# A sparse message passing stage with gathers: a new order of its 21 jobs, and a table for the points at which landed rows are used

## The chip, the core and the metric

The kernel runs on one core of one Trainium2 chip. The metric is the device time of one execution in microseconds. Three runs of the kernel before took 1090.53, 1090.66 and 1091.41 us, median 1090.66 us. Engines: PE is TensorE, DVE is VectorE, ACT is ScalarE, POOL is GpSimd, SP is SyncE, which here only issues transfers.

## The reference, cut to what matters

Four graph layers run one after the other on the same 2048 nodes with 128 features, each followed by a residual sum and a layer norm. The change touches the first layer alone:

```python
s = node_feats @ msg_w[:, :D].T                       # 2048 x 128
d = node_feats @ msg_w[:, D:].T                       # 2048 x 128
messages = gelu(s[:, None, :] + d[None, :, :] + msg_b)    # for every pair (i, j)
aggregated = einsum('ijd,ij->id', messages, adj)
combined = concatenate([node_feats, aggregated], axis=-1)
new_feats = combined @ upd_w.T + upd_b
h = gelu(new_feats) + node_feats
return layernorm(h) * ln_w + ln_b
```

`adj` is 2048 x 2048 and mostly zero: the chance of an edge falls with the square root of both node numbers, so that row 0 has many neighbours and row 2000 few. A message is needed only where adj is not zero. The kernel therefore finds the nonzero entries of each row, gathers the rows of d that belong to them, adds s, takes the GELU, and sums with the weights of adj. The later layers (a Chebyshev filter, a GRU and an attention) take the whole matrix.

## The kernel before

The rows of adj are cut into 16 tiles of 128 rows, tile 0 with the busiest rows. `JOBS` lists 21 jobs. A TILE job takes one tile and keeps its `BASE` strongest columns per row: 32 for tile 0, 14 for tile 1, 6 to 12 for the others. A SPLIT job takes the first 32 rows again, each cut into four pieces on four groups of partitions, with 28 slots. Rows of a tile with more neighbours than slots are written down by a small product on PE for their group of tiles (`GROUPS`), and a SPILL job handles the surplus of one group. Rows that fit nowhere are flagged and done densely at the end of the stage.

Each slot is one gather: `indirect_dma_start` on POOL (line 435) takes 128 rows of d, one per partition, by an index column. There are 216 of them. They are bundled in 60 units of two to four gathers (`SIZES`), and the landing place `gath` is a ring of four units (`RING`). What happens to a unit:

- POOL issues its gathers. Unit u needs the index column of its job (`s_ext`) and the sum of unit u - 4 (`s_unit`), since it takes the same place in the ring.
- DVE adds s (`feed_unit`, line 986), after waiting for the landing.
- ACT makes the diagonal matrices with the weights (line 1527) and the GELU (line 1532).
- PE multiplies and sums (lines 585, 587 and 590). The last unit of a job is followed by a copy to the result on ACT (line 1536).

The order of the work is written out by hand on every engine as a loop over steps n, one per job. In step n, DVE runs `extract(n)`: the eight largest entries of each segment (line 1012), their positions (line 1018), sorting rounds (lines 1031 and 1033), the index column (line 1039; 1036 for the SPLIT job, 1100 for a SPILL job), and one instruction per slot that picks the weight (line 1045). It must place the surplus rows of the tile before (lines 1080 to 1084), which needs a product of PE. Between these parts stand calls of `feed()`. In a SPILL job `copy_record` (lines 1100 to 1106) stands in place of `extract`. ACT counts the nonzeros of the tile (lines 1492 and 1494), copies the turned tile that PE has made (line 1508) and then handles units. PE turns the tile (line 533), sums units and records the surplus (line 564). SP loads the tile after next (lines 333 and 347) when PE, ACT and the index column of the tile that has the place are done with it.

Before, the units that DVE, ACT and PE handle in step n are always all units of job n - 2, one per call of `feed()` and the rest at the end of the step. With the split job, the sum is held in one bank for tile 0 and the split job together (`SUMS`, `ENDS_SUM`).

After the 21 steps, DVE works out the list of flagged rows (lines 1167 to 1178), makes one-hot matrices for them (`pick_hot`, line 1186), PE turns them to row numbers (line 625), and POOL gathers these rows of adj (line 447); the dense batch starts when ACT makes `adj_parts` from them (line 1562). The rest of the kernel is not touched by the change.

## Time and profile before

| what | value |
| --- | --- |
| median of three runs | 1090.66 us |
| the profiled execution, whole time | 1091.8 us |
| its span | 1090.1 us |
| PE, DVE, ACT, POOL busy, share of the span | 80%, 57%, 49%, 21% |
| gathers (line 435) | 216, 206.8 us of POOL |
| the stage of the 21 jobs on DVE, first to last | 11.9 to 338.8 us |
| start of the dense batch (`adj_parts` on ACT) | 366.3 us |

The span is cut in slices of 27 us on the page; slices 1 to 13 are the stage in question. There, PE is at 3 to 7 tenths with a granted clock of 5 to 6 tenths, DVE at 2 to 9, and POOL at 2 to 7. From slice 17 on, PE is at 9 tenths. A row of the views gives the line, the engine, the operation and the names of what it writes and reads; what stands behind a left arrow is what ended the idle time before it.

### The profile page before, as it was taken

To read this page: it belongs to the slowest core of one execution; us is meant where nothing else is said; L and a number is where in the kernel's file an instruction comes from. 1 tells how busy PE (TensorE), PEld (TensorE's weight loads), DVE (VectorE), ACT (ScalarE), POOL (GpSimd) and SP (SyncE) were. 2 spreads that over 40 slices of the span, in tenths; PEclk is the share of its full clock that TensorE was granted. 3 is DMA by queue.
4 is the path that set the end of the run, shared out by engine and by line. 5 is a ranking of instruction groups with operands and counts; after the bars stand their busy time and mean duration, and the time that the engine had idled before them with its cause. 6 is when DMAs were issued, how large, how long until landed. Compare 5 with 4: busy or idle time off the path is not lost.

```text
span 1090.1 us, 15648 instructions
## 1 busy us (share of the span) xinstructions
PE 866.9 (80%) x5550; PEld 599.7 (55%) x5551; DVE 624.3 (57%) x2280; ACT 538.7 (49%) x961; POOL 227.5 (21%) x302
## 2 busy tenths in 40 slices
PE   6653446575666568999999998995989999999995
PEld 5553445464566434454544444442667777777774
DVE  6998248596983555111110113114578888888885
ACT  4872547476772435000000002212678888888885
POOL 2564776767653020000000000002000000000000
PEclk9555656656655888999999998999889999999998
DMA  5431233243512022433323320001000110101101
GB/s 177 154 121 30 51 92 90 87 124 90 151 46 65 10 69 71 142 116 116 99 89 101 116 78 0 23 0 38 1 20 21 40 41 21 40 22 40 36 7 40
DMA packets 31663, 72.87 MB, mean 67 GB/s; under 512 B 7008, under 2 KB 14688, under 8 KB 29408
## 3 DMA queue, kind: packets, MB, share of 16 engines
q1 hardware_dynamic: 24528, 56.64, 16.0%
q0 software_dynamic: 7056, 15.22, 6.1%
q8 instruction: 45, 0.74, 0.3%
q14 instruction: 34, 0.28, 0.1%
HBM read 61.35 MB, written 10.49 MB: 66 GB/s over the span
## 4 chain that ended last, share of the span: by engine, by line
PE 56%; DVE 19%; ACT 10%; issue 8%; POOL 4%; DMA 2%; DVEq 0%; SPq 0%; ACTq 0%; POOLq 0%
PE psum L760 19%; PE psum L894 6%; PE psum L774 5%; POOL pool_high L435 4%; PE psum L905 4%; PE psum L585 3%; PE psum L882 3%; DVE masked_scores L1378 3%; DVE pool_low L1045 3%; DVE pool_low L1018 2%; DMA pool_high<-d_rows_dram,column 2%; ACT adjT L1492 2%; PE psum L533 1%; PE psum L726 1%; PE psum L868 1%
## 5 line engine op out<-in xcount | busy, mean ns | idle before, releaser
L435 POOL DMA_INDIRECT pool_high<-d_rows_dram,column x216 | 206.8, 957 | 128.5 <-issue 58.9
L760 PE MATMUL psum<-adjT,pool_low 128*128 128x512 f32 x384 | 166.3, 593 | 0.0
L894 PE MATMUL psum<-ident,masked_scores 128*128 128x128 f32 x1024 | 134.1, 280 | 9.8 <-ACT pool_low L1687 3.6
L1691 ACT ACTIVATE masked_scores<-masked_scores,pool_high 128x2048 f32<-128x2048 f32 x64 | 128.9, 2013 | 15.0 <-DVE pool_high L1378 15.0
L585 PE MATMUL psum<-diag,pool_high 128*128 128x128 f32 x324 | 75.7, 418 | 67.8 <-ACT pool_high L1532 59.2
L894 PEld LDWEIGHTS psum<-ident,masked_scores 128*128 128x128 f32 x1024 | 112.1, 142 | 30.7 <-issue 6.3
L760 PEld LDWEIGHTS psum<-adjT,pool_low 128*128 128x128 f32 x384 | 72.4, 190 | 87.4 <-issue 87.4
L585 PEld LDWEIGHTS psum<-diag,pool_high 128*128 128x128 f32 x324 | 67.8, 314 | 75.3 <-ACT pool_high L1532 38.9
L1582 ACT ACTIVATE pool_low<-psum 128x512 f32<-128x512 f32 x24 | 13.9, 592 | 176.8 <-PE psum L719 176.8
L1299 DVE SCALAR_TENSOR_TENSOR pool_low<-psum,pool_low 128x512 f32<-128x512 f32 x12 | 8.3, 691 | 157.2 <-PE psum L760 157.2
L882 PE MATMUL psum<-k_stack,q_stack 128*128 128x512 f32 x256 | 84.6, 435 | 7.8 <-DVE pool_high L1378 6.9
L1378 DVE CUSTOM_DVE_ANT_0 masked_scores<-psum,penalties_in,pool_high 128x1024 f32<-128x1024 f32 x64 | 82.2, 1284 | 2.8 <-PE psum L882 0.6
L1378 DVE CUSTOM_DVE_ANT_0 masked_scores<-psum,penalties_in 128x1024 f32<-128x1024 f32 x64 | 78.2, 1222 | 1.1 <-PE psum L882 0.6
L533 PE MATMUL psum<-ident,pool_high 128*128 128x128 f32 x256 | 52.3, 370 | 30.2 <-ACT adjT L1508 28.9
L1532 ACT ACTIVATE pool_high<-pool_high 128x512 f32<-128x512 f32 (+2 forms) x60 | 34.7, 579 | 83.2 <-DVE pool_high L986 83.2
L905 PE MATMUL psum<-pool_low 128*32 128x128 f32 x672 | 64.8, 275 | 0.0
L905 PE MATMUL psum<-pool_high,pool_low 128*32 128x128 f32 x672 | 64.6, 275 | 0.0
L1045 DVE SCALAR_TENSOR_TENSOR pool_low<-pool_low,picked_and_weights 128x56 f32<-128x56 f32 (+2 forms) x288 | 64.3, 288 | 0.4
L533 PEld LDWEIGHTS psum<-ident,pool_high 128*128 128x128 f32 x256 | 43.6, 199 | 36.3 <-ACT adjT L1508 34.0
L774 PE MATMUL psum<-adjT,pool_low 128*128 128x512 f32 x128 | 59.0, 617 | 3.4 <-ACT pool_low L1463 3.4
L1527 ACT ACTIVATE diag<-ident,picked_and_weights 128x128 f32<-128x128 f32 x188 | 60.1, 389 | 2.7 <-PE psum L585 2.2
L476 POOL TENSOR_SCALAR pool_high<-pool_high 128x128 f32<-128x128 f32 x1 | 0.5, 537 | 285.0 <-DMA pool_high<-in_L_gnn_bk_dram 285.0
(291 smaller groups left out, 1567.9 us busy)
## 6 DMA issues: line engine op xcount, KB each, us to landing
pool_high<-in_adj_dram SPq DMA_DIRECT2D x16, 1024.0 KB
pool_high<-in_adj_dram SPq DMA_DIRECT2D x32, 512.0 KB, 4.9
penalties_in<-penalties_dram SPq DMA_DIRECT2D x16, 512.0 KB, 3.3
penalties_dram<-penalties_low SPq DMA_DIRECT2D x16, 256.0 KB, 2.3
penalties_dram<-penalties_high SPq DMA_DIRECT2D x16, 256.0 KB, 4.9
pool_high<-d_rows_dram,column POOLq DMA_INDIRECT x216, 2.6
d_rows_dram<-adjT SPq DMA_DIRECT2D x4, 256.0 KB, 2.7
out_dram<-pool_low SPq DMA_DIRECT2D x4, 256.0 KB, 2.7
```

Source lines behind the costliest of these rows:

```text
L435: gp.indirect_dma_start(out=gath[:, u % RING, j, :], out_offset=None, in_=d_rows, in_offset=bass.IndirectOffsetOnAxis(ap=column[:, n % 3, ...
L533: ins = pe.transpose(psum[:, n % 2, PT * j:PT * j + PT], adj_in[:, m % 2, PT * i:PT * i + PT], eye)
L585: ins = pe.matmul(psum[:, bank, 0:PT], rows, scale, start=first, stop=last, skip_group_check=True)
L760: ins = pe.matmul(psum[:, 4 + n % 2, :], term_rows[k - 1][:, m, :], adjT[:, m, BANK * q:BANK * q + BANK], start=m == 0, stop=m == NT - 1)
L774: ins = pe.matmul(psum[:, 4 + q % 2, :], x2_rows[:, m, :], adjT[:, m, BANK * q:BANK * q + BANK], start=m == 0, stop=m == NT - 1)
L882: ins = pe.matmul(psum[:, 2 * a + j, :], qs[:, h, PT * t:PT * t + PT], ks[:, h, 1024 * a + BANK * j:1024 * a + BANK * j + BANK], start=Tru ...
L894: ins = pe.transpose(psum[:, 4 + n % 3, PT * j:PT * j + PT], masked[:, i % MASKS, PT * m:PT * m + PT], eye)
L905: ins = pe.matmul(psum[C * h:C * h + C, 7, 0:PT], v_rows[:, m, C * h:C * h + C], turned[(H * t + h) % len(turned)][:, m, :], start=m == 0, ...
L1045: ins = ve.scalar_tensor_tensor(slot(4)[:, at:at + wide], cand_key[:, 0:wide], key[:, k:k + 1], cand_val[:, 0:wide], ALU.is_equal, ALU.mul ...
L1378: ve.tensor_tensor_reduce(masked[:, i % MASKS, 1024 * a:1024 * a + 1024], flat[:, 1024 * a:1024 * a + 1024], pen_in[:, t % 2, 1024 * a:102 ...
L1527: ins = ac.activation(diag[:, u % 2, j, :], eye, ACT.Copy, scale=scale)
L1691: ac.activation(masked[:, i % MASKS, :], masked[:, i % MASKS, :], ACT.Exp, scale=-1.0, bias=row_min[:, i % 4, 1:2], accum_out=den[:, t, h: ...
```

## The change

The new kernel has the same jobs, slots, units, ring of four units and number of gathers. Five things differ.

1. The order of `JOBS`. Tile 0 with its 32 slots is now the first job, the SPLIT job moves from the 6th place to the 17th. The order in the tail (tiles 13, 14, 15 and the last SPILL job) stays.
2. The table `FEEDS` has a row per step and in it a number per call of `feed()`: how many units DVE handles there. The units run on through the jobs; a step no longer ends with the rest of a job. Units 0 to 2, all of tile 0, are handled in step 1. ACT and PE take in each step the same units as DVE (`fed_in`). There are 24 steps; before, 23. Each `extract` has one more call of `feed()` at its end.
3. The rings of three index columns and of four key and weight tables become arenas: `column` of 96 words and `picks` of 384 words, in which each job takes what it needs. `arena` works out, for each job, the last earlier job that had the same words, and `wait_arenas` waits for that one.
4. The SPLIT job has a sum of its own, copied over the first 32 columns of tile 0's result.
5. At the end, `pick_rows` is cut in two. DVE makes `pick_hot`, then handles the units of step 21, and takes the row numbers after that. On PE the sums of a step now stand ahead of `pick_nodes` and `flag_rows`.

```diff
-JOBS = [(TILE, 6), (TILE, 7), (TILE, 8), (TILE, 9), (TILE, 0), (SPLIT, 0), (SPILL, 0), (TILE, 1), (TILE, 2), (TILE, 3),
-        (SPILL, 1), (TILE, 4), (TILE, 5), (TILE, 10), (SPILL, 2), (TILE, 11), (TILE, 12), (TILE, 13), (TILE, 14),
+JOBS = [(TILE, 0), (TILE, 6), (TILE, 7), (TILE, 8), (TILE, 9), (TILE, 1), (SPILL, 0), (TILE, 3), (TILE, 2), (TILE, 4),
+        (SPILL, 1), (TILE, 10), (TILE, 11), (TILE, 5), (TILE, 12), (SPILL, 2), (SPLIT, 0), (TILE, 13), (TILE, 14),
         (TILE, 15), (SPILL, 3)]
...
+FEEDS = ((0, 0, 0, 0, 0, 0, 0, 0, 0, 0), (2, 0, 1, 0, 0, 0), (1, 1, 0, 1, 0, 0), (1, 0, 1, 0, 1, 0), (0, 1, 0, 1, 0, 0),
...
+FED = [sum(sum(points) for points in FEEDS[:n]) for n in range(STEPS + 1)]
+PICK_WORDS, COLUMN_WORDS = 384, 96
...
+def arena(widths, words):
+
+    starts, free_of, at = [], [], 0
+    for n, width in enumerate(widths):
+        at = 0 if at + width > words else at
+        free_of.append(max((k for k in range(n) if starts[k] < at + width and at < starts[k] + widths[k]), default=None))
+        starts.append(at)
+        at += width
+    return starts, free_of
...
-            def sum_units(n):
...
+            def sum_units(step):
+                for u in fed_in(step):
+                    n = JOB_OF[u]
+                    kind, i = JOBS[n]
+                    if u == FIRST[n] and n >= 2:
+                        pe.wait_ge(s_aggc, n - 1)
...
+                if n < STEPS:
+                    sum_units(n)
+                if 1 <= n <= NJ and JOBS[n - 1][0] == TILE:
+                    pick_spilled(n - 1)
+                if n == NJ - 1:
+                    flag_prefix()
                 if n == NJ:
                     pick_nodes(0)
                 if n == NJ + 1:
                     flag_rows()
-                if 2 <= n < NJ + 2:
-                    sum_units(n - 2)
...
+            def feeder(step):
+
+                points, units = iter(FEEDS[step]), iter(fed_in(step))
 
                 def feed():
-                    if units:
-                        feed_unit(units.pop(0), n)
-                    return len(units)
+                    for _ in range(next(points)):
+                        feed_unit(next(units))
                 return feed
...
+            def wait_arenas(n):
+
+                if PICK_AFTER[n] is not None:
+                    ve.wait_ge(s_diag, FIRST[PICK_AFTER[n] + 1])
+                    ve.wait_ge(s_picked, sum(k <= PICK_AFTER[n] for k in TILE_JOBS))
+                if COLUMN_AFTER[n] is not None:
+                    for u in range(max(FED[n], FIRST[COLUMN_AFTER[n]]), FIRST[COLUMN_AFTER[n] + 1]):
+                        landed(u)
...
-                if n >= 4:
-                    ve.wait_ge(s_diag, FIRST[n - 3])
-                    ve.wait_ge(s_picked, sum(k <= n - 4 for k in TILE_JOBS))
+                wait_arenas(n)
...
-                feed = feeder(n - 2)
+                feed = feeder(n)
...
-            pick_rows(0)
-            for n in (NJ - 2, NJ - 1):
-                feed = feeder(n)
-                while feed():
-                    pass
-            add_spilled(NJ - 1)
+            make_pick_hot(0)
+            for step in range(NJ, STEPS):
+                feeder(step)()
+                for k in SPILL_JOBS:
+                    if ENDS[k] == step - 1:
+                        add_spilled(k)
+                if step == NJ:
+                    take_rows(0)
...
+            def keep_sum(n):
+
+                kind, i = JOBS[n]
+                wide = SPLIT_ROWS if kind == SPLIT else PT
...
+                ac.wait_ge(s_unit, FIRST[n + 1])
+                if kind == SPLIT:
+                    ac.wait_ge(s_sadd, spill_count(GROUP_OF[0] + 1))
+                ac.activation(target, psum[:, 2 + n % 2, 0:wide], ACT.Copy).then_inc(s_aggc, 1)
```

The instructions of DVE, first place: in the kernel before, the end of the SPLIT job (the picking instructions of its 28 slots, then the flag) and the SPILL job behind it. The rows named L986 are the adds that `feed()` issues.

```order
L1045 SCALAR_TENSOR_TENSOR pool_low,picked_and_weights<-pool_low,picked_and_weights 128x184 x28
L1067 TENSOR_SCALAR pool_low,edge_count<-picked_and_weights 128x28
L1071 TENSOR_TENSOR small_columns<-edge_count 128x1
L1091 TENSOR_SCALAR flags<-psum 32x1
L986 TENSOR_TENSOR pool_high<-pool_high,pool_low 128x512 x8
L1100 TENSOR_SCALAR column<-psum 128x5
L1101 COPY picked_and_weights<-psum 128x5
```

Nothing stands between the eight adds of tile 0's eight units, and the index column of the SPILL job is behind them.

The same engine in the new kernel, from the end of the first job (tile 0) into the second (tile 6). L1028 is now the line of the adds.

```order
L1120 TENSOR_TENSOR flags<-edge_count 128x1
L1063 MAX pool_low<-pool_high 128x8 x7
L1028 TENSOR_TENSOR pool_high<-pool_high,pool_low 128x512 x2
L1069 MAX_INDEX pool_low<-pool_low,pool_high 128x8 x7
L1130 SCALAR_TENSOR_TENSOR spill_pos<-psum,spilled 128x1
L1132 TENSOR_SCALAR pool_high<-pool_high,spill_pos 128x128
L1134 SCALAR_TENSOR_TENSOR flags<-spill_pos,flags 128x1
L1074 TENSOR_TENSOR pool_low<-pool_low 128x56
L1075 SCALAR_TENSOR_TENSOR pool_low<-pool_low 128x56
L1080 MAX picked_and_weights<-pool_low 128x8
L1082 MATCH_REPLACE pool_low<-picked_and_weights,pool_low 128x56
```

The units of tile 0 are now spread over the searches of the next three tiles, here two of them behind the first search.

PE, second place: the kernel before, behind the last step. L608 is the last product for the flags, L625 the row numbers, L585 and L590 the sums of units, L617 the flag rows, L601 the surplus rows of the last group.

```order
L608 MATMUL psum<-flags,pool_high 128x16
L625 MATMUL psum<-rowid,pool_high 128x1 x16
L585 MATMUL psum<-diag,pool_high 128x128 x7
L617 MATMUL psum<-ident,flags 128x128 x16
L590 MATMUL psum<-pool_high,diag 128x128 x5
L601 MATMUL psum<-pool_high 128x512
```

The same place in the new kernel, where L646, L663, L623, L655 and L628 are these lines.

```order
L646 MATMUL psum<-flags,pool_high 128x16
L623 MATMUL psum<-diag,pool_high 128x128 x7
L663 MATMUL psum<-rowid,pool_high 128x1 x16
L623 MATMUL psum<-diag,pool_high 128x128 x7
L655 MATMUL psum<-ident,flags 128x128 x16
L628 MATMUL psum<-pool_high,diag 128x128 x5
```

A bundle of seven products, the sums of job 18, stood ahead of the flags' products and is now behind them and ahead of the row numbers, as the work of step 21. Behind the row numbers are the sums of 7 and 5 gathers in both.

## Rows read from the trace of the kernel before

**Rows 1.** Busy time by stretch, VectorE: stretch, length, busy (instructions), granted clock, DMA share, GB/s.
```profile
11.90:338.83 326.93, 248.92 (x1375) 0.61 0.34 94
36.16:48.17 12.01, 11.66 (x65) 0.50 0.54 173
60.10:82.03 21.93, 21.08 (x142) 0.58 0.41 133
```
**Rows 2.** Waits of VectorE, 11 to 339 us: total us, times, longest.
```profile
DVE pool_high L986 <- DMA pool_high<-d_rows_dram,column: 58.3, 19, 7.6
DVE column L1100 <- PE psum L564: 4.9, 1, 4.9
DVE spill_pos L1080 <- PE psum L547: 3.9, 1, 3.9
DVE spill_pos L1080 <- PE psum L545: 0.8, 1, 0.8
```
**Rows 3.** VectorE in order of time: start, us, what, idle before it.
```profile
21.97 0.17 DVE L1039 TENSOR_SCALAR column<-picked_and_weights 128x8 int32<-128x8 f32 x1
...
71.78 0.39 DVE L1039 TENSOR_SCALAR column<-picked_and_weights 128x32 int32<-128x32 f32 x1
...
104.63 2.47 DVE L986 TENSOR_TENSOR pool_high<-pool_high,pool_low 128x512 f32<-128x512 f32 x4
114.72 0.69 DVE L986 TENSOR_TENSOR pool_high<-pool_high,pool_low 128x512 f32<-128x512 f32 x1 [7.62 <-DMA pool_high<-d_rows_dram,column]
```
**Rows 4.** The gathers in order of time, first, unit 12 and last.
```profile
23.04 1.19 POOL L435 DMA_INDIRECT pool_high<-d_rows_dram,column  x1 [18.86 <-DVE column L1039]
...
108.38 0.94 POOL L435 DMA_INDIRECT pool_high<-d_rows_dram,column  x1 [10.12 <-PE psum L585]
...
338.51 0.94 POOL L435 DMA_INDIRECT pool_high<-d_rows_dram,column  x1 [0.30 <-issue]
```
**Rows 5.** The gathers alone, 108 to 170 us: ns min/median/max, first and last start.
```profile
L435 POOL DMA_INDIRECT pool_high<-d_rows_dram,column x50: 940/944/1086, 108.4 to 169.7; - x50
...
DMA to landing us min/median/max: 2.4/2.6/4.0
```
**Rows 6.** Waits of GpSimd, 11 to 340 us.
```profile
POOL pool_high L435 <- PE psum L585: 43.0, 15, 10.1
```
**Rows 7.** Behind the last step: VectorE, then TensorE, then ScalarE, in order of time.
```profile
338.83 2.29 DVE L1186 TENSOR_TENSOR pool_high<-pos,iota_r 128x2048 f32<-128x2048 f32 x1 [0.95 <-DVE loop_counts L1178]
...
348.37 0.16 DVE L1192 CAST rows_i<-psum 128x1 int32<-128x1 f32 x1 [6.88 <-PE psum L625]
...
349.52 0.89 DVE L986 TENSOR_TENSOR pool_high<-pool_high 128x384 f32<-128x384 f32 x2
...
341.27 6.96 PE L625 MATMUL psum<-rowid,pool_high 128*128 128x1 f32 x32 [7.55 <-DVE pool_high L1186]
349.89 3.33 PE L585 MATMUL psum<-diag,pool_high 128*128 128x128 f32 x14 [1.67 <-issue]
...
366.33 1.91 ACT L1562 ACTIVATE adj_parts<-pool_low 128x2048 fp32r<-128x2048 f32 x1 [0.28 <-issue]
```
**Rows 8.** ScalarE in one step with two units.
```profile
276.70 1.90 ACT L1492 ACTIVATE adjT<-pool_high 128x2048 f32<-128x2048 f32 x1
...
283.68 1.26 ACT L1527 ACTIVATE diag<-ident,picked_and_weights 128x128 f32<-128x128 f32 x4
284.85 0.61 ACT L1532 ACTIVATE pool_high<-pool_high 128x512 f32<-128x512 f32 x1
...
289.10 1.90 ACT L1492 ACTIVATE adjT<-pool_high 128x2048 f32<-128x2048 f32 x1
```
**Rows 9.** Gathers while VectorE was 96% busy, then while it was 40% busy.
```profile
L435 POOL DMA_INDIRECT pool_high<-d_rows_dram,column x38 | 36.9, 971 | 25.8 <-PE psum L585 15.4 <-issue 10.4
...
L435 POOL DMA_INDIRECT pool_high<-d_rows_dram,column x50 | 47.3, 947 | 25.1 <-issue 13.4 <-PE psum L585 10.4 <-PE psum L587 1.2
```
**Rows 10.** Waits of SyncE's queue, 20 to 340 us.
```profile
SPq L347 <- DVE column L1039: 253.9, 12, 69.9
```

More of the change, by code:

```diff
@@ L30 @@
 TILE_JOBS = [n for n, (kind, _) in enumerate(JOBS) if kind == TILE]
+SPILL_JOBS = [n for n, (kind, _) in enumerate(JOBS) if kind == SPILL]
 COUNTED = [n for n, (kind, _) in enumerate(JOBS) if kind != SPILL]
@@ L54, with pick_width @@
 FIRST = [sum(len(job) for job in UNITS[:n]) for n in range(NJ + 1)]
-SUMS = [sum(kind != SPLIT for kind, _ in JOBS[:n + 1]) - 1 for n in range(NJ)]
-ENDS_SUM = [n + 1 == NJ or SUMS[n + 1] != SUMS[n] for n in range(NJ)]
+JOB_OF = [n for n in range(NJ) for _ in UNITS[n]]
 RING = 4
+FEEDS = ((0, 0, 0, 0, 0, 0, 0, 0, 0, 0), (2, 0, 1, 0, 0, 0), (1, 1, 0, 1, 0, 0), (1, 0, 1, 0, 1, 0), (0, 1, 0, 1, 0, 0),
[3 rows of a table added]
+STEPS = len(FEEDS)
+FED = [sum(sum(points) for points in FEEDS[:n]) for n in range(STEPS + 1)]
+ENDS = [next(step for step in range(STEPS) if FED[step + 1] >= FIRST[n + 1]) for n in range(NJ)]
+PICK_WORDS, COLUMN_WORDS = 384, 96
+def pick_width(n):
+    return -(-all_slots(n) // 8) * 8
+def arena(widths, words):
[6 more added lines that the diff above has]
+    return starts, free_of
+PICK_AT, PICK_AFTER = arena([2 * pick_width(n) for n in range(NJ)], PICK_WORDS)
+COLUMN_AT, COLUMN_AFTER = arena([base_slots(n) for n in range(NJ)], COLUMN_WORDS)
 EDGES = {"low": [round((k / 7) ** 2 * N / 16) * 16 for k in range(8)],
@@ L64 @@
 CAND = 8 * 23
-DEEP = 48
 RB = 64
@@ L124, in graph_network @@
         flags = sb("flags", [PT, NT])
-        picks = sb("picked_and_weights", [PT, 4, 2, DEEP])
+        picks = sb("picked_and_weights", [PT, PICK_WORDS])
         edge_count = sb("edge_count", [PT, 4])
         keep = sb("keep", [PT, 1])
-        column = sb("column", [PT, 3, 32], i32)
+        column = sb("column", [PT, COLUMN_WORDS], i32)
         fold = sb("fold", [PT, SPLIT_ROWS])
@@ L306, in spill_count, with picks_of, column_for, fed_in @@
             return sum(len(spill_chunks(k)) for k in range(g))
+        def picks_of(n):
+            return picks[:, PICK_AT[n]:PICK_AT[n] + 2 * pick_width(n)].rearrange("p (k w) -> p k w", k=2)
+        def column_for(n):
+            return column[:, COLUMN_AT[n]:COLUMN_AT[n] + base_slots(n)]
+        def fed_in(step):
+            return range(FED[step], FED[step + 1])
         def steps_of(engine, b):
@@ L661, in dense_batch @@
                               start=True, stop=True).then_inc(s_dout, 1)
-            for n in range(NJ + 3):
-                if n >= 3 and JOBS[n - 3][0] == SPILL:
-                    scatter_spilled(n - 3)
+            for n in range(STEPS + 1):
+                for k in SPILL_JOBS:
+                    if ENDS[k] == n - 1:
+                        scatter_spilled(k)
                 if 1 <= n <= NJ and JOBS[n - 1][0] == TILE:
@@ L1071, in extract @@
                 ve.tensor_tensor(target, here, found, ALU.not_equal).then_inc(s_flagged, 1)
+                feed()
             def place_spilled(n):
@@ L1155, in _ @@
                     meanwhile()
-                    while feed():
-                        pass
+                    feed()
                     copy_record(n)
@@ L1160, in _ @@
                     extract(n, feed, meanwhile)
-                    while feed():
-                        pass
-                if n >= 3 and JOBS[n - 3][0] == SPILL:
-                    add_spilled(n - 3)
+                for k in SPILL_JOBS:
+                    if ENDS[k] == n - 1:
+                        add_spilled(k)
             ve.wait_ge(s_flagp, 1)
@@ L1231, in _ @@
             ve.wait_ge(s_tp, NQ * NT)
-            pick_rows(0)
-            for n in (NJ - 2, NJ - 1):
-                feed = feeder(n)
-                while feed():
-                    pass
-            add_spilled(NJ - 1)
+            make_pick_hot(0)
+            for step in range(NJ, STEPS):
+                feeder(step)()
+                for k in SPILL_JOBS:
+                    if ENDS[k] == step - 1:
+                        add_spilled(k)
+                if step == NJ:
+                    take_rows(0)
+            for k in SPILL_JOBS:
+                if ENDS[k] == STEPS - 1:
+                    add_spilled(k)
             ve.wait_ge(s_sadd, spill_count(len(GROUPS)))
@@ L1509, in copy_turned_adj, with gelu_units @@
                                   ACT.Copy).then_inc(s_tpc, 1)
-            def gelu_units(n):
-                kind, i = JOBS[n]
-                k = 0
-                for u in range(FIRST[n], FIRST[n + 1]):
+            def gelu_units(step):
+                for u in fed_in(step):
+                    n = JOB_OF[u]
+                    kind, i = JOBS[n]
+                    k = sum(SIZES[FIRST[n]:u])
                     if u == FIRST[n]:
```

69 lines of the change are left out of this document (30 added, 39 removed), and 3 rows, old and new, of the table FEEDS.

## The prediction, made blind

> **What bounds the kernel now.** I read the slices of the page first: in slices 1 to 13 no engine is full and TensorE's clock is at its lower level, so this stage is bound by waits between engines. Then the chain that ended last: up to 338 us it jumps between VectorE, GpSimd's gathers, ScalarE and TensorE. Then VectorE's stretch and waits. From its first search at 11.90 to the one-hot matrices at 338.83 it is busy for 248.9 of 326.9 us [rows 1], and 58.3 of the idle 78 us are waits for landings, 19 of them [rows 2]. The rest is small gaps and waits on TensorE that belong to the surplus rows (4.9, 3.9, 0.8) [rows 2]. So VectorE sets the end, and what it waits for is GpSimd.
>
> GpSimd is not full either. Gathers start every 1.251 us ((169.7 - 108.4)/49) [rows 5], so 216 need 270.2 us, but the first starts at 23.04 and the last at 338.51 [rows 4]: 316.4 us with its own 0.94, that is 46 us of idle time, of which 43.0 us wait for a sum on TensorE that frees a place of the ring [rows 6].
>
> The two waits are one mechanism. While VectorE searches tile 0 and the split job it adds almost nothing, the ring fills, and GpSimd stands for up to 10.1 us (the gather at 108.38) [rows 4]. When VectorE then adds tile 0's eight units in a row, four are there (104.63), and each of the others costs a landing, 7.62 us for the first [rows 3]. From 108 to 170 VectorE is busy for about 40% [rows 9]. Each engine stands still in turn, because the units of a job are used all in one step, and the jobs differ from 2 units to 8.
>
> **The change part by part.** Work: the same 216 gathers, 60 adds, GELUs and sums. Nothing is removed but waits.
>
> *VectorE without landing waits.* 11.90 + 326.93 - 58.3 = 280.5 for the start of the one-hot matrices. Two adds of about 0.6 us now stand behind them (units 54 and 55), so 279.3. The new call of feed() at the end of a step costs nothing by itself.
>
> *New waits of VectorE.* A SPILL step is short, and its first work is to place the rows of the tile before, for which TensorE must have done with the sums of the step before. Before, that was seen once behind a tile at 3.9 us and once at 0.8 [rows 2]. There are now three more SPILL steps (6, 10, 15) that directly follow a tile step whose units were handled late. I take the 3.9 of the nearest row for each, 11.7 us; the ends are 3 x 0.8 = 2.4 and 3 x 4.9 = 14.7. That gives 291.0.
>
> *Landing waits that stay.* The table must match two clocks. Tile 0 as the first job: its step took 21.9 us with two adds [rows 1]; without them (-1.2) and with the four adds for d that the first step does (4 x 0.7 = 2.8), it ends at 11.9 + 23.5 = 35.4. A tile step with two adds took 12.0 us [rows 1], with three 12.6, so step 3 ends at 73.3. GpSimd: tile 0's column took 11.7 us (71.78 - 60.10) [rows 3]; with the same corrections it stands at 25.2, and the first gather 1.07 us behind it (23.04 - 21.97) [rows 3, 4], 26.2. Unit 8, the last that step 3 uses, is gather 36: 26.2 + 45.0 + 2.6 to landing [rows 5] = 73.8. The two clocks meet within half a microsecond, and later VectorE falls behind the gathers (11.7 us of new waits), so landings are mostly there. The ends are 0 and 58.3; I take 2.5 us, five units in the first three steps at 0.5 each. Start of the one-hot matrices: 293.5, for 338.83.
>
> *Behind the last step.* Before, from there to the dense batch's first instruction on ScalarE it took 366.33 - 338.83 = 27.5 us [rows 7]. Now the sums of units 54 and 55 stand ahead of the row numbers on TensorE: from the add to the first product 1.5 us (348.37 to 349.89), then 3.3 us of products [rows 7], together +4.8, less nothing, since the same 12 gathers are left behind the row numbers. The ends are 0, if the adds come early enough, and 7, the length of the row number products. So the dense batch starts at 293.5 + 32.3 = 325.8, that is 40.5 us earlier.
>
> *Arenas.* For each job the last user of the same words is at least four jobs back from the SPLIT job on, and its diagonals were made steps ago. By the table no column has units that are still to land. Cost 0; ScalarE's lag hides it. If that cover went, it would be one ScalarE step, 12.4 us (276.70 to 289.10) [rows 8].
>
> *SPLIT's own sum.* One more copy and wait on ScalarE, about 2.5 us, not on the path. Its place near the end puts 28 gathers where VectorE has small tiles to search.
>
> *GpSimd as the other bound.* 26.2 + 270.2 = 296.4 for the last gather if it never waits, landed at 299.0. From the end of the last add to the dense batch it was 366.33 - 350.41 = 15.9 us [rows 7]. So the dense batch can't start before 299.0 + 0.5 + 15.9 = 315.4, a gain of 50.9 at most. My 325.8 leaves GpSimd 10 us of idle time out of 46.
>
> *GpSimd under a denser VectorE.* With VectorE 96% busy a gather took 971 ns, with 40% 947 ns [rows 9]; 216 x 0.024 = 5.2 us at most, and this in a place with 10 us of room, so 0. The Trainium skill (SBUF — State Buffer, section "SBUF: two separate sides") warns that GpSimd can't write its descriptors while VectorE runs an operation that takes both ports, and tells of a transfer held back severalfold. The trace doesn't show that: in the busy stretch there are 38 gathers at a mean of 971 ns. By the rule the gathers would stretch as VectorE closes its gaps; by the rows they don't, and only the case of the full gain loses chance by it.
>
> *Sum.* 1091.8 - 40.5 = 1051.3 for a profiled execution. The profiled one was 1.1 us over the median, so 1050.2 as the median. What follows the stage (724 us) is untouched.
>
> **Rivals.**
>
> A, the gathers run through. Then 315.4 holds and the time is 1091.8 - 50.9 - 1.1 = 1039.8. For it: the table's fit of the two clocks. Against it: ring waits appear wherever ScalarE is late, and units of three gathers leave only 3 x 3.75 = 11 us for landing, add, GELU and sum.
>
> B, ScalarE keeps half of the waits. Its step is a rigid chain: counting, four copies of the turned tile, then the units, then a wait for the last sum. With two units it took 12.4 us [rows 8], and each more unit is 1.26 + 0.61 = 1.9, so 14.3 with three, where VectorE has 12.6. ScalarE would fall behind by 1.7 us in each of about ten steps with three units and win it back only in the SPILL steps, which have no count and no copies. GpSimd then waits for the ring and VectorE for landings. If half of the 58.3 stays (29.2 instead of 2.5), the time is 1050.2 + 26.7 = 1076.9. Against it: the stage gives ScalarE some 310 us.
>
> C, the other side: the loads of adj come late. A tile is loaded only when ScalarE has counted the tile that had its place. Now it is VectorE's column that ends this wait, in 12 of the loads [rows 10], so ScalarE is early. If ScalarE runs behind VectorE by more than a step (12 us), each load is late and every search waits. 14 loads are at stake; from 58.3 us of removed waits 40.5 us are my gain, so it would take 40.5/14 = 2.9 us per load to come out even, and at 4 us each the time is 1090.7 - 40.5 + 56 = 1106. Against it: ScalarE would also starve GpSimd first, and VectorE would wait with it.
>
> D, the change moves the waits without shortening the chain: same sums, same ring of four, 1090.7.
>
> **How the numbers follow.** Forecast with its unknowns (1044 to 1059) 60%; A 10%; B 24%; C 3%; D 3%. A measurement of this kernel can tell about 0.2%, 2.2 us, from no change. A and B and the forecast are all faster, so faster 0.94, within 0.2% 0.02 (most of D), slower 0.04. The range that holds 8 in 10 takes the forecast's own, half of A and the nearer part of B: 1040 to 1070.
>
> **What would show it.** In the new profile: the one-hot matrices start near 293 us; VectorE's waits for landings are under 10 us; new waits of VectorE on the surplus positions at steps 6, 10 and 15, together near 12 us; GpSimd's wait for sums falls from 43 to about 10 us; the first gather starts near 26 us; from one-hot matrices to `adj_parts` 32 us for 27.5. It is wrong if VectorE's landing waits stay above 25 us (B), or if the searches wait for adj (C).

## The result, and the profile after

The changed kernel takes 1052.64 us, the median of four runs (1052.13 to 1053.75), against 1090.72 us of the kernel before beside it: a ratio of 0.9659, with a 95% interval of 0.9648 to 0.9671 (the quotient of the two medians, 0.9651, lies in it). The forecast was 1050.2 us, in a range of 1040 to 1070. The profiled execution has a span of 1050.8 us, for 1090.1 before.

The page first: the span and the first lines of part 1, and DVE and POOL in 40 slices, now of 26 us.

```profile
span 1050.8 us, 15639 instructions
...
PE 867.9 (83%) x5550; PEld 599.0 (57%) x5551; DVE 623.5 (59%) x2280; ACT 539.6 (51%) x962; POOL 230.3 (22%) x302
...
DVE  6989899879734561110111140134588898989895
...
POOL 1777667777760200000000000030000000000000
```

No engine's busy time has moved by more than 3 us (GpSimd, 227.5 to 230.3; VectorE, 624.3 to 623.5). What has gone is idle time. TensorE's granted clock is hardly another cause: over the stage it was 0.61 before [rows 1] and 0.63 now, and TensorE was busy for 187.0 and 186.1 us of it. VectorE's stage now runs from 12.16 to 296.29, where it ran from 11.90 to 338.83 [rows 1]. The stretch, all engines (PE, PEld, DVE, ACT, POOL busy, then granted clock, DMA share, GB/s):

```profile
12.16:296.29 284.13, 186.12 (x893) 164.45 (x891) 246.33 (x1373) 195.38 (x400) 198.80 (x207) 0.63 0.39 106
```

Busy time is 246.3 for 248.9 us [rows 1] and the idle time 37.8 for 78.0 us. The waits of VectorE and of GpSimd in the changed kernel, total, times, longest; line 1028 is the add, 1130 the placing of surplus rows, 1150 the record of a SPILL job, 473 the gather:

```profile
DVE spill_pos L1130 <- PE psum L585: 17.4, 4, 6.3
DVE pool_high L1191 <- ACT pool_low L1527: 7.1, 1, 7.1
DVE pool_high L1028 <- DMA pool_high<-d_rows_dram,column: 6.8, 5, 1.7
DVE column L1150 <- PE psum L602: 4.4, 1, 4.4
...
POOL pool_high L473 <- PE psum L623: 11.2, 12, 2.8
POOL pool_high L473 <- PE psum L625: 1.9, 2, 1.6
```

Two numbers answer to each other. VectorE's waits for landings fell from 58.3 to 6.8 us [rows 2]. GpSimd's waits for a free place of the ring fell from 49.5 us (43.0 for the sums of line 585 [rows 6], 5.3 and 1.2 for those of lines 590 and 587) to 13.1 us (11.2 and 1.9). In their place stand 17.4 us of waits for surplus positions; 4.7 us of such were there before [rows 2].

The end of the stage in the changed kernel, in order of time, as in [rows 7]: VectorE, then TensorE, ScalarE and GpSimd.

```profile
296.29 2.29 DVE L1234 TENSOR_TENSOR pool_high<-pos,iota_r 128x2048 f32<-128x2048 f32 x1 [0.95 <-DVE loop_counts L1226]
298.87 1.15 DVE L1028 TENSOR_TENSOR pool_high<-pool_high,pool_low 128x512 f32<-128x512 f32 x2
310.41 0.16 DVE L1242 CAST rows_i<-psum 128x1 int32<-128x1 f32 x1 [10.39 <-PE psum L663]
312.49 0.42 DVE L1028 TENSOR_TENSOR pool_high<-pool_high 128x256 f32<-128x256 f32 x1 [0.38 <-DMA pool_high<-d_rows_dram,column]
...
300.31 3.33 PE L623 MATMUL psum<-diag,pool_high 128*128 128x128 f32 x14 [8.85 <-issue]
303.43 6.83 PE L663 MATMUL psum<-rowid,pool_high 128*128 128x1 f32 x32
315.05 4.47 PE L655 MATMUL psum<-ident,flags 128*128 128x128 f32 x32
...
328.09 1.91 ACT L1625 ACTIVATE adj_parts<-pool_low 128x2048 fp32r<-128x2048 f32 x1 [0.28 <-issue]
...
308.63 0.94 POOL L473 DMA_INDIRECT pool_high<-d_rows_dram,column  x1 [0.30 <-issue]
```

The dense batch starts at 328.09, 38.2 us earlier than at 366.33 [rows 7]; from there to the end it is 722.7 us for 723.8 before. The last add (312.49) waits 0.38 us for its landing: VectorE's and GpSimd's ends meet.

### The profile page after: what moved, and what is told of

Read it like the earlier page. It is cut to its first block, busy times and chain, and to the rows that moved or that the text cites. A ratio compares the mean times of both kernels' runs of the same rounds, so it can differ in the third digit from the quotient of the medians.

```text
span 1050.8 us, 15639 instructions
## 1 busy us (share of the span) xinstructions
PE 867.9 (83%) x5550; PEld 599.0 (57%) x5551; DVE 623.5 (59%) x2280; ACT 539.6 (51%) x962; POOL 230.3 (22%) x302
## 4 chain that ended last, share of the span: by engine, by line
PE 59%; DVE 17%; ACT 9%; issue 8%; POOL 4%; DMA 2%; SPq 0%; DVEq 0%; ACTq 0%; POOLq 0%
PE psum L799 20%; PE psum L933 7%; PE psum L813 5%; POOL pool_high L473 4%; PE psum L944 4%; PE psum L623 3%; PE psum L921 3%; DVE masked_scores L1434 2%; ACT masked_scores L1754 2%; DVE pool_low L1094 2%; DVE pool_low L1069 2%; PE psum L571 2%; PE psum L765 2%; ACT diag L1584 1%; DVE pool_low L1063 1%
## 5 line engine op out<-in xcount | busy, mean ns | idle before, releaser
L473 POOL DMA_INDIRECT pool_high<-d_rows_dram,column x216 | 209.6, 970 | 95.8 <-issue 61.3
L799 PE MATMUL psum<-adjT,pool_low 128*128 128x512 f32 x384 | 166.3, 592 | 0.0
L623 PE MATMUL psum<-diag,pool_high 128*128 128x128 f32 x324 | 75.9, 415 | 73.7 <-ACT pool_high L1588 57.5
L623 PEld LDWEIGHTS psum<-diag,pool_high 128*128 128x128 f32 x324 | 67.1, 308 | 81.8 <-ACT pool_high L1588 44.3
L813 PE MATMUL psum<-adjT,pool_low 128*128 128x512 f32 x128 | 56.2, 593 | 3.4 <-ACT pool_low L1519 3.4
L921 PEld LDWEIGHTS psum<-k_stack,q_stack 128*128 128x128 f32 x256 | 41.7, 192 | 25.3 <-DVE pool_high L1434 21.1
L944 PEld LDWEIGHTS psum<-pool_low 128*32 128x32 f32 x672 | 52.5, 110 | 5.3 <-issue 5.3
```

The lines of the kernel that those rows point to most:

```text
L473: gp.indirect_dma_start(out=gath[:, u % RING, j, :], out_offset=None, in_=d_rows, in_offset=bass.IndirectOffsetOnAxis(ap=column_for(n)[:, ...
L623: ins = pe.matmul(psum[:, 2 + n % 2, 0:PT], rows, scale, start=first, stop=last, skip_group_check=True)
L799: ins = pe.matmul(psum[:, 4 + n % 2, :], term_rows[k - 1][:, m, :], adjT[:, m, BANK * q:BANK * q + BANK], start=m == 0, stop=m == NT - 1)
L813: ins = pe.matmul(psum[:, 4 + q % 2, :], x2_rows[:, m, :], adjT[:, m, BANK * q:BANK * q + BANK], start=m == 0, stop=m == NT - 1)
L921: ins = pe.matmul(psum[:, 2 * a + j, :], qs[:, h, PT * t:PT * t + PT], ks[:, h, 1024 * a + BANK * j:1024 * a + BANK * j + BANK], start=Tru ...
L944: ins = pe.matmul(psum[C * h:C * h + C, 7, 0:PT], v_rows[:, m, C * h:C * h + C], turned[(H * t + h) % len(turned)][:, m, :], start=m == 0, ...
```

## The experiments

Every time is a median beside runs of the kernel before; ratios are to it. The five columns on the right are from one profiled execution of each kernel, and that one can be several us off the median: it took 1067.3 us for x2, 1055.3 for x3 and 1048.1 for x7. "Landing" and "surplus" are VectorE's waits in the stage, for landings and ahead of the instruction that places surplus rows.

| kernel | us | ratio (95%) | one-hot matrices | last gather ends | dense batch | landing | surplus |
| --- | --- | --- | --- | --- | --- | --- | --- |
| before | 1090.7 | 1 | 338.83 | 339.46 | 366.33 | 58.3 | 4.7 |
| changed | 1052.6 | 0.9659 (0.9648 to 0.9671) | 296.29 | 309.57 | 328.09 | 6.8 | 17.4 |
| x1, new order, old rule | 1078.5 | 0.9898 (0.9868 to 0.9927) | 327.44 | 328.07 | 354.25 | 44.5 | 7.9 |
| x2, old order, own table | 1062.9 | 0.9746 (0.9724 to 0.9769) | 296.20 | 326.62 | 341.41 | 10.3 | 12.3 |
| x3, rings | 1052.3 | 0.9650 (0.9628 to 0.9672) | 300.81 | 313.66 | 330.08 | 7.5 | 18.3 |
| x4, positions early | 1049.4 | 0.9620 (0.9590 to 0.9650) | 295.19 | 309.73 | 326.28 | 11.2 | 9.5 |
| x5, flag rows early | 1049.2 | 0.9628 (0.9610 to 0.9645) | 296.34 | 309.63 | 323.14 | 6.6 | 18.2 |
| x6, three edits | 1048.0 | 0.9621 (0.9599 to 0.9642) | 294.94 | 306.79 | 321.77 | 12.2 | 6.0 |
| x7, row numbers first | 1051.8 | 0.9658 (0.9638 to 0.9678) | 295.64 | 313.63 | 325.35 | 5.9 | 17.6 |
| x8, changed, slow ScalarE | 1069.2 | 0.9809 (0.9792 to 0.9825) | 314.00 | 326.76 | 345.50 | 13.7 | 28.5 |
| x9, before, slow ScalarE | 1116.3 | 1.0243 (1.0213 to 1.0273) | 364.51 | 367.61 | 391.40 | 60.0 | 26.2 |
| x10, changed, slow GpSimd | 1070.9 | 0.9816 (0.9789 to 0.9844) | 313.97 | 329.69 | 344.93 | 30.6 | 10.6 |
| x11, x6 without its third edit | 1053.9 | 0.9665 (0.9642 to 0.9688) | 295.57 | 308.88 | 327.50 | 11.9 | 8.7 |

**x1_new_order_old_rule: the order without the table.**

```diff
-FEEDS = ((0, 0, 0, 0, 0, 0, 0, 0, 0, 0), (2, 0, 1, 0, 0, 0), (1, 1, 0, 1, 0, 0), ...
...
+CALLS = [1 if JOBS[n][0] == SPILL else 5 + (all_slots(n) - 1) // 8 for n in range(NJ)] + [1, 1]
+FEEDS = tuple(
+    tuple(int(i < UNITS_OF(s)) if i < c - 1 else max(0, UNITS_OF(s) - (c - 1)) for i in range(c))
+    for s, c in enumerate(CALLS))
```

> The new order of jobs with the old rule: in step n VectorE, ScalarE and TensorE take the units of job n - 2, one per call and the rest at the step's end; tile 0's eight units all fall in step 2. Theory 1 (the table carries the gain, since it spreads the units): landing waits of VectorE go from 6.8 us back to 40 or more, 14 to 16 us of them in the step of tile 7 and about 12 in the step that takes the split job's seven units; time 1075 to 1083 us. Theory 2 (the order carries it, because tile 0's 32 gathers come at once and give GpSimd a stock): landing waits stay under 15 us and the time is 1050 to 1060 us.

Measured 1078.45 us. VectorE's waits in it:

```profile
DVE pool_high L1032 <- DMA pool_high<-d_rows_dram,column: 44.5, 18, 5.0
DVE spill_pos L1134 <- PE psum L589: 7.9, 4, 4.3
```

This is inside what the first theory expected. Landing waits are at 44.5 us for 6.8, of them 20.2 us in the step of tile 7 (14 to 16 had been expected) and 12.0 us in the step of the split job's units. With the old rule, the new order, the arenas, the split job's own sum and the new tail on TensorE give 12.3 of 38.1 us together. It is the spreading of the units that removes the waits.

**x2_old_order_table: the table without the order.** The list of jobs and the shared sum of the kernel before, with a table made for them:

```diff
-JOBS = [(TILE, 0), (TILE, 6), ...
+JOBS = [(TILE, 6), (TILE, 7), (TILE, 8), (TILE, 9), (TILE, 0), (SPLIT, 0), (SPILL, 0), ...
...
+FEEDS = ((0, 0, 0, 0, 0, 0), (0, 1, 0, 0, 1, 0), (0, 0, 0, 0, 0, 1), (0, 0, 0, 0, 0, 0), (1, 1, 2, 0, 0, 0, 0, 1, 0,
+         0), (1, 0, 1, 1, 0, 1, 1, 0), (0,), (1, 0, 0, 1, 0, 0, 2), (0, 1, 1, 0, 0, 1, 0), (0, 1, 0, 1, 0, 1), (1,),
...
```

> The old order of jobs (tiles 6, 7, 8, 9, then tile 0 and the split job with its shared sum) with a table of its own that spreads the units over VectorE's calls by the two clocks, and with the arenas. Theory 1: the table alone removes most landing waits in the old order too: they fall from 58 to under 15 us, time 1052 to 1064 us. Theory 2 (order): while VectorE searches tile 0 and the split job (44 us) no new gathers can be asked for, GpSimd idles, and at most a third of the 38 us comes: 1075 to 1083 us.

Measured 1062.89 us, inside what the first theory expected: without the new order the table, with the arenas and the new tail, gives 27.8 of 38.1 us. The profiled execution was the slowest of the four, 4.4 us over the median, so its rows show too large a distance. VectorE reaches the one-hot matrices at 296.20, nearly as in the changed kernel, but with ten units still to handle for six: the table made for this order puts four more behind them. GpSimd's gathers end at 326.62 for 309.57. The stretches with the gathers alone show where it lost them, first this kernel, then the changed one:

```profile
23.00:100.00 77.00, 47.59 (x50) 0.59 0.36 111
100.00:200.00 100.00, 75.14 (x76) 0.60 0.35 102
200.00:300.00 100.00, 68.75 (x73) 0.60 0.36 91
```
```profile
23.00:100.00 77.00, 56.66 (x59) 0.65 0.41 120
100.00:200.00 100.00, 72.19 (x77) 0.63 0.45 122
200.00:300.00 100.00, 73.27 (x75) 0.57 0.28 70
```

GpSimd is nine gathers, 11 us, behind at 100 us and twelve at 300 us. Before 100 us it stood 7.4 us for index columns (0.93, 4.23 and 2.26 us ahead of units 2, 4 and 6) and 8.28 us ahead of unit 7, for the sum of unit 3, which this table places late, in step 4. It stood 6.53 us more ahead of unit 54, behind the one-hot matrices. With tile 0 first, GpSimd has 32 gathers to ask for from 25.66 on and first stands ahead of unit 19, at 121.7 us. So a part of the order's share is a stock of work for GpSimd, the 7.4 us for columns; whether another table for the old order would have saved the rest was not tested. The two parts overlap a little: 12.3 + 27.8 is 40.1 for the 38.1 of both.

**x3_rings: the arenas taken back.**

```diff
-PICK_AT, PICK_AFTER = arena([2 * pick_width(n) for n in range(NJ)], PICK_WORDS)
-COLUMN_AT, COLUMN_AFTER = arena([base_slots(n) for n in range(NJ)], COLUMN_WORDS)
+PICK_AT, PICK_AFTER = [96 * (n % 4) for n in range(NJ)], [n - 4 if n >= 4 else None for n in range(NJ)]
+COLUMN_AT, COLUMN_AFTER = [32 * (n % 3) for n in range(NJ)], [n - 3 if n >= 3 else None for n in range(NJ)]
```

> The changed kernel with the memory of column and picks cut as before, as rings of three and of four equal places; each job waits for the job three (column) or four (key) places earlier. Theory 1 (the arenas cost nothing and are needed only where the lag of the units is long): VectorE waits at steps 3 and 4 for tile 0's last landings and diagonals, 2 to 6 us in all, and at step 19 for the split job's, 5 to 10 us; time 1055 to 1065 us. Rival (the old rings would have done): within 1 us of 1052.6.

Measured 1052.31 us: the rival was right. The arenas gain nothing that can be measured here. Of the waits that I had expected, those at steps 3 and 4 are not there, and that of step 19 is 2.6 us long for 5 to 10:

```profile
DVE picked_and_weights L1080 <- DMA pool_high<-d_rows_dram,column: 2.6, 1, 2.6
```

The profiled execution, the slowest of four (1055.28 us), reaches the one-hot matrices 4.5 us later and the dense batch 2.0 us later; the median shows neither. One row of its tail will be needed below: the row numbers took 3.98 us for 6.83, behind a pause of TensorE of 9.18 us.

```profile
304.83 3.33 PE L623 MATMUL psum<-diag,pool_high 128*128 128x128 f32 x14 [9.18 <-ACT pool_high L1588]
307.95 3.98 PE L663 MATMUL psum<-rowid,pool_high 128*128 128x1 f32 x32
```

**x9_before_slow_scalar and x8_after_slow_scalar: ScalarE's share.** In both kernels ScalarE's first counting pass is done twice, some 31 us of added work (by the pages ScalarE is busy 31.4 us more in the first and 29.4 in the second).

```diff
                 ac.activation(target, source, ACT.Sign).then_inc(s_act, 1)
-                ac.wait_ge(s_act, m + 1)
+                ac.wait_ge(s_act, 2 * m + 1)
+                ac.activation(target, source, ACT.Sign).then_inc(s_act, 1)
+                ac.wait_ge(s_act, 2 * m + 2)
```

> The kernel before, with ScalarE's first pass of the count (1.9 us for a tile, 0.9 for the split job) done twice: 31 us more work on ScalarE in the stage. If ScalarE's chain has room (it waited 83 us for VectorE's adds), 3 to 12 us slower: 1094 to 1103. If ScalarE's chain is what paces the stage, nearly all of it shows: 1115 to 1122 us.

> The changed kernel, with ScalarE's first pass of the count done twice: 31 us more work on ScalarE in the stage. If the changed kernel's stage is paced by VectorE and the surplus positions, with ScalarE close behind (it now waits only 28.7 us for VectorE's adds), a part shows, more than in the kernel before: 10 to 20 us, 1063 to 1073. If ScalarE has lots of room: under 5 us. If ScalarE's chain is the pace: 25 to 31 us, 1078 to 1084.

Measured 1116.25 us before, 25 us more: the range that I had given for a ScalarE that paces the stage, not that for room. After, 1069.15 us, 16.5 us more, as expected. My reading of 83 us of ScalarE's waits as room was wrong for the kernel before. The figure was also too high: it counts one wait of 15.9 us behind the stage. In the stage ScalarE waited 67.3 us for adds before and 20.1 us in the changed kernel. The waits of VectorE and of ScalarE in the slowed kernel before:

```profile
DVE pool_high L986 <- DMA pool_high<-d_rows_dram,column: 60.0, 22, 7.6
DVE spill_pos L1080 <- PE psum L547: 16.8, 6, 8.8
DVE spill_pos L1080 <- PE psum L545: 9.4, 2, 5.7
...
ACT pool_high L1534 <- DVE pool_high L986: 58.1, 17, 11.4
```

VectorE's landing waits did not shrink to make room: 21.5 us more stand as waits for surplus positions (26.2 for 4.7), GpSimd's waits for a free place grew from 49.5 to 72.6 us, and ScalarE waits only 9.2 us less for adds (58.1 for 67.3). So ScalarE is a part of the loop, since its GELU stands between the add and the sum that frees the place. I read this as stretches where ScalarE paces (one tile after the other) and others where the landings pace (108 to 170 us), so that slack in one doesn't help in the other; no run separates them. In the changed kernel 47% of the added work is absorbed (14.5 of 31 us) where it was 19%.

**x10_slow_gpsimd: GpSimd's share.** Three tiny fills ahead of each unit, 23 us in all (a unit's first gather starts 1.64 us behind the last one's start for 1.25):

```diff
+                    for again in range(3):
+                        gp.memset(keep[:, :], 0.0).then_inc(s_extra, 1)
+                        gp.wait_ge(s_extra, 3 * u + again + 1)
```

> The changed kernel with three tiny fills on GpSimd ahead of each unit's gathers, about 0.7 us per unit by the tiny fills at the program's start, some 40 us of work in all, shown by the trace. GpSimd's gathers have about 12 us of idle time here. If GpSimd is the bound right behind VectorE (the first run with early positions says so), all but some 10 us shows: 25 to 35 us slower. If VectorE's own time is the bound with room on GpSimd, under 15 us shows.

The fills came out shorter than the 40 us written there, so neither range fits as written. Measured 1070.94 us, 18.3 us more for 23 us of work: all but 5 us show, and VectorE's landing waits grow from 6.8 to 30.6 us, so GpSimd is the bound right behind VectorE. The fills and the gathers:

```profile
151.31 0.94 POOL L477 DMA_INDIRECT pool_high<-d_rows_dram,column  x1 [0.30 <-issue]
152.25 0.43 POOL L474 MEMSET keep<- 128x1 f32 x3
152.95 0.94 POOL L477 DMA_INDIRECT pool_high<-d_rows_dram,column  x1 [0.27 <-POOL keep L474]
```

**x4_positions_early: the new wait taken away.** In the step ahead of a SPILL job, TensorE makes the surplus positions before the last unit's sum:

```diff
+                    if u + 1 == FED[step + 1] and step + 1 in SPILL_JOBS:
+                        spill_positions(step)
...
-                if 1 <= n <= NJ and JOBS[n - 1][0] == TILE:
+                if 1 <= n <= NJ and JOBS[n - 1][0] == TILE and n not in SPILL_JOBS:
                     spill_positions(n - 1)
```

> The changed kernel, but in the four steps that stand ahead of a SPILL job TensorE makes the products for the surplus positions before the sum of the step's last unit instead of after it. Theory 1 (VectorE's 17.4 us of waits for surplus positions stand behind sums on TensorE): they fall to under 6 us, VectorE's one-hot matrices start 8 to 12 us earlier than 296.3, and of that 5 to 10 us reach the end, since the gathers (last one at 308.6) have about 10 us of room: time 1043 to 1048 us. Rival (the wait is handed on: VectorE then waits for landings, as GpSimd is the bound): within 2 us of 1052.6.

Measured 1049.35 us (1045.23 to 1051.39); the interval of its ratio meets that of the changed kernel, so a gain of 3 us isn't shown. The waits:

```profile
DVE pool_high L1030 <- DMA pool_high<-d_rows_dram,column: 11.2, 7, 2.9
DVE spill_pos L1132 <- PE psum L585: 8.7, 3, 4.1
DVE column L1152 <- PE psum L602: 7.2, 3, 3.6
```

The median lies between the ranges of both theories, but the mechanism is the rival's: 8 us of waits for positions went, 4.4 came back as landings and 2.8 as waits for the record, and the one-hot matrices start only 1.1 us earlier. With x10 it says the same thing from both sides: VectorE and GpSimd are nearly level.

**x7_rows_before_sums: the tail's order undone on TensorE.**

```diff
+                if n == NJ:
+                    pick_nodes(0)
                 if n < STEPS:
                     sum_units(n)
...
-                if n == NJ:
-                    pick_nodes(0)
```

> The changed kernel with the row numbers on TensorE ahead of the sums of step 21, as before the change; it undoes the part for which 4.8 us were charged. Theory 1 (the row numbers gate VectorE's adds, and only the last two units come late, 0.4 us of waiting): row numbers at about 305.5 instead of 310.4, but the gathers of units 58 and 59 wait for the later sums of 54 and 55 and land 3 to 4 us later, so the time stays within 2 us of 1052.6. Theory 2 (the 4.8 us are simply on the path): 1047.5 to 1049 us.

Measured 1051.76 us (1048.08 to 1054.22), within 1 us of the changed kernel, as the first theory said. The row numbers come at 305.19 for 310.41, and the ring takes it back:

```profile
307.70 0.94 POOL L473 DMA_INDIRECT pool_high<-d_rows_dram,column  x1 [6.25 <-PE psum L623]
```

The gather of unit 58 waits 6.25 us for the sum of unit 54, and the last gather ends at 313.63 for 309.57. The profiled execution was the fastest of the four and still reaches the dense batch 2.7 us earlier than the changed kernel's. Its one-hot matrices start 0.65 us earlier, and TensorE was granted 1.00 from 312 to 320 us for 0.71, so that the later seven sums and the flag rows took 2.18 and 3.74 us for 3.33 and 4.47: the 2.7 us are mostly the clock, and not the order.

**x5_flag_rows_early: the flag rows in TensorE's pause.**

```diff
                 if n == NJ - 1:
                     flag_prefix()
+                    flag_rows()
...
-                if n == NJ + 1:
-                    flag_rows()
```

> The changed kernel, but the products for the flagged rows (4.5 us of TensorE) stand right behind the flags' prefix, where TensorE waits for 8.9 us, and no longer between the sums of the last two jobs. Theory 1 (in the tail TensorE's chain sums, flag rows, last sums sets the start of the dense batch): 3.3 to 4.5 us faster, 1048 to 1049.5 us. Rival (ScalarE's GELU of the last units sets it): under 1 us.

Measured 1049.21 us, 3.4 us faster than the changed kernel (the two intervals just miss each other); the first theory's number, but not by its mechanism alone. TensorE around the pause in this kernel, and the two stretches for all engines:

```profile
291.74 5.90 PE L655 MATMUL psum<-ident,flags 128*128 128x128 f32 x32 [0.20 <-DVEq L1153]
...
302.38 3.63 PE L663 MATMUL psum<-rowid,pool_high 128*128 128x1 f32 x32
...
288.00:296.00 8.00, 7.80 (x38) 7.72 (x38) 3.95 (x23) 1.44 (x5) 6.17 (x7) 0.50 0.25 58
296.00:306.00 10.00, 7.15 (x60) 6.72 (x59) 3.59 (x4) 3.36 (x10) 8.06 (x7) 0.99 0.19 42
```

In the changed kernel:

```profile
288.00:296.00 8.00, 3.47 (x18) 3.36 (x16) 3.97 (x23) 1.44 (x5) 6.17 (x7) 0.50 0.25 57
296.00:306.00 10.00, 5.68 (x27) 5.72 (x28) 3.59 (x4) 3.36 (x10) 8.00 (x7) 0.50 0.20 41
```

In this kernel TensorE was granted 0.99 (2.4 GHz) from 296 to 306 us, where it had 0.50 (1.2 GHz), and the row numbers took 3.63 us for 6.83. That the filled pause did it is not shown: in x3 the pause was open and the row numbers took 3.98 us, and in x1 it was open too (9.45 us) and they took 3.88 us. How the gain divides between the moved flag rows and the clock stays open.

**x6_all_three and x11_positions_and_flags: together.** x6 has the edits of x4 and x5, and the adds of step 21 ahead of the one-hot matrices; x11 leaves the third out.

```diff
+            feeder(NJ)()
             make_pick_hot(0)
             for step in range(NJ, STEPS):
-                feeder(step)()
+                if step > NJ:
+                    feeder(step)()
```

> The changed kernel with three edits at once: the products for the surplus positions ahead of the last unit's sum in the steps before SPILL jobs, the products for the flagged rows in TensorE's pause behind the flags' prefix, and the adds of step 21 ahead of the one-hot matrices. Apart, the first gave 2 us or nothing (the wait was handed on to landings) and the second 3.4 us. If GpSimd's gathers end at 309 to 310 us here too and bound the tail, the gain is that of the second edit and at most 2 us more: 1046 to 1049 us. If the parts add up with the third (the sums of step 21 end 1 us earlier): 1044 to 1046 us.

> The first two edits of the run before, without the third. If the third (adds of step 21 ahead of the one-hot matrices) is worth its 1 us, this is 1 us slower than that run; if it only delays the one-hot matrices by its 1.2 us, the same or 1 us faster. 1045 to 1049 us.

x6 is the fastest kernel, 1048.03 us, 4.6 us under the changed one, and its interval lies just below the other's. x11 is a miss: 1053.92 us, nothing gained by two edits of which one had given 3.4 us. Only the third edit stands between the two kernels, and they ran side by side: each of x6's five runs (1047.68 to 1050.37) is under each of x11's five (1051.29 to 1054.60), by 5.9 us in the median, where I had expected 1 us or nothing. So x6's gain can't be put down to x5's edit, which x11 has too. In x6 TensorE goes from the flag rows into the sums at 295.32 without a pause, the row numbers take 3.70 us, and VectorE has them at 301.22 for 309.26 in x11; this is from one profile of each. The stretches of x11, then the same end of the tail in the changed kernel:

```profile
288.00:296.00 8.00, 7.81 (x38) 7.73 (x37) 4.52 (x24) 1.44 (x5) 6.17 (x7) 0.50 0.26 58
296.00:306.00 10.00, 7.92 (x43) 7.63 (x41) 3.16 (x4) 3.36 (x10) 7.87 (x8) 0.67 0.20 47
298.00:300.00 2.00, 0.39 (x3) 0.42 (x4) 1.30 (x3) 1.12 (x4) 1.70 (x2) 1.00 0.14 33
300.00:302.00 2.00, 2.00 (x12) 1.87 (x11) 0.00 (x0) 0.80 (x3) 1.39 (x3) 0.58 0.18 41
302.00:309.00 7.00, 7.00 (x35) 7.00 (x33) 0.00 (x0) 1.44 (x5) 5.36 (x6) 0.50 0.27 54
317.00:327.50 10.50, 8.65 (x42) 6.47 (x40) 4.10 (x9) 0.66 (x3) 0.08 (x1) 0.67 0.11 25
```
```profile
321.00:328.00 7.00, 5.61 (x38) 4.49 (x38) 4.11 (x9) 0.38 (x1) 0.00 (x0) 1.00 0.16 38
```

Up to 296 us TensorE did the same work at nearly the same time as in x5 (7.81 and 7.80 us of 8). The clock rose in x11 too, but it had fallen again when the row numbers began at 302.29, and they took 6.83 us. What the moved flag rows are worth is visible all the same: ScalarE copies the last sum at 317.39 for 320.67 in the changed kernel, 3.3 us earlier, 0.7 of it because the one-hot matrices start earlier. But from the product behind it to the dense batch it took 9.8 us at a granted clock of 0.67, for 7.1 us at 1.00, and 2.7 of the 3.3 us were lost there. What decides the clock between x5 and x11 stays open. One profile of each stands behind it.

## Why the prediction was right

- **What bounds the kernel before.** Right that the units used all in one step cost the time, by x1 and x2. Incomplete in "what it waits for is GpSimd": x9 shows that ScalarE's chain is a part of the loop, since 25 of 31 us of added work showed. TensorE's clock was not at its lower level throughout either: it was 0.61 over the stage [rows 1], where 0.50 is the lower level.
- **VectorE's waits for landings are what goes.** Right. Forecast to fall to 2.5 us, measured 6.8: 3.1 us in step 3 and 3.8 us between 155 and 191 us, where I had put none. (Step 3's end comes to 73.2 in the working, not 73.3; nothing hangs on it.) x1 shows that the spreading does it: without it 44.5 us stand.
- **New waits for surplus positions.** Right in place (steps 6, 10 and 15) and in total: forecast 11.7, measured 12.7 (5.62, 0.75 and 6.33). No single one was the 3.9 that I had put for each, so the closeness of the total is in part luck. The fourth, 4.75 us at step 20, was there before with 3.9 us.
- **The one-hot matrices.** Forecast 293.5, measured 296.29. It is 2.8 us late: landing waits were 4.3 us and surplus waits 1.0 us over the forecast, and VectorE's own time was a little shorter.
- **Behind the last step.** Forecast 32.3 us to the dense batch, measured 31.8. But I had charged the 4.8 us to the row numbers alone. x7 takes them back and its median gains nothing, since the ring then delays the last gathers. The term was right, the thought that it could be saved would not have been. The whole tail also moves with TensorE's clock, for which the sum has no term: in x11 the clock cost 2.7 us behind the last sum.
- **GpSimd as the other bound.** The first gather was forecast at 26.2, measured 25.66; the end at 296.4 if it never waits, measured 309.57, with 13.1 us of waits for the ring.
- **GpSimd under a denser VectorE.** Right at 0, but "the trace doesn't show that" was a wrong reading. By the rule of the Trainium skill (SBUF — State Buffer, "SBUF: two separate sides") the shared ports are a lock, and GpSimd is kept out of them for the whole of a VectorE instruction that holds them. The trace agrees: 16 gathers of the changed kernel start inside an add or the making of the one-hot matrices, 0.09 us or more behind its start and with over 0.13 us of it left, and each ends 0.81 to 0.82 us after that instruction, however long it was. Two that started within 0.04 us of its start were not held. Two of the 16:

```profile
86.04 0.69 DVE L1028 TENSOR_TENSOR pool_high<-pool_high,pool_low 128x512 f32<-128x512 f32 x1
86.31 1.23 POOL L473 DMA_INDIRECT pool_high<-d_rows_dram,column  x1 [0.30 <-issue]
...
296.37 3.02 POOL L473 DMA_INDIRECT pool_high<-d_rows_dram,column  x1 [0.30 <-issue]
```

  The add ends at 86.73 and the gather at 87.54; the one-hot instruction ends at 298.58 and the gather at 299.39. The price is small because these instructions are short and a gather seldom starts inside one: over the usual 0.944 us they cost 5.1 us in all, 2.1 of it in the one of 3.02 us, and 2.4 us (12 gathers) in the kernel before. The median stays at 944 ns with VectorE at 87%, the mean is 970 for 957 ns.
- **Arenas at 0.** Right, and x3 shows more: the old rings would have done.
- **Rival A** (gathers run through): no; 13 us of ring waits stayed. **Rival B** (ScalarE keeps half): not in size, but x8 shows that it is near: 16.5 of 31 us of added work. **Rival C** (late loads of adj): the wait of the searches for adj is 0.8 us, once, as before.
- **Where the gain went in shares.** I had not split it between order and table. x1 and x2 do, roughly: 12 and 28 us, each with the arenas and the new tail in it.

The sum came out 2.4 us low: 4.3 us of landing waits and 1 us of positions, less 3 us of small gains.

## What to carry to other kernels

When one engine alternates between its own long work and the use of landed data, look at the longest stretch without a use against the ring's depth: here four units of 5 us against 22 us of searching. A table that places each use by two clocks, the issuing engine's and the using one's, gave 28 us with the same instructions; with the job with the most transfers first as well it was 10 us more, in part because the issuing engine is then supplied. After that, test an engine with a little added work before calling its waits room: 53% of it showed in the time on ScalarE (81% in the kernel before) and 80% on GpSimd, and single waits that were removed turned up on the next engine. And where a tail of some 30 us is compared between single profiles, look at TensorE's granted clock first: here it moved the tail by some 2 to 4 us, to the good or to the bad, as much as the edits did.

## What I had not expected of the hardware

TensorE's granted clock at the same products was not the same in kernels that had done nearly the same before. With an 8.9 us pause filled, the row numbers took 3.63 us in one kernel (x5, granted 0.99) and 6.83 us in another (x11, 0.50 by then), with the same 7.8 us of busy time from 288 to 296 us. With the pause open they took 6.83 us in the changed kernel and 3.98 us in x3.

A gather that starts well inside an add or the one-hot instruction of VectorE ends 0.81 to 0.82 us behind that instruction, in all 16 cases of the changed kernel. The longest took 3.02 us for the usual 0.94.
